# VectorE's order of work in the first relational convolution of a graph network

**Profiler page.** One profiled execution on the slowest core, in us unless ns is written; L12 is line 12 of the kernel. 1 busy time (PEld: TensorE's weight loads), 2 busy tenths in 40 slices (PEclk: granted clock), 3 DMA queues, 4 the chain that ended last, 5 costly groups with the idle time before them and its releaser, 6 DMA issues.

```text
span 7382.3 us, 95103 instructions
## 1 busy us (share of the span) xinstructions
PE 5100.1 (69%) x35932; PEld 3189.8 (43%) x35932; DVE 2881.2 (39%) x8139; ACT 1023.3 (14%) x2385; POOL 3605.2 (49%) x3575
## 2 busy tenths in 40 slices
PE   2777699945555555555555346888888868888888
PEld 1455466623333333333333233444444544454444
DVE  5767651145555555555555221111111211111112
ACT  2444430011111111111111000000000000000000
POOL 4000000065556555555555664666666556666665
PEclk6888899956566666666666667999999989999999
DMA  2222225433333333333333333445445444444443
GB/s 73 120 86 86 114 100 226 185 116 101 98 101 98 101 97 98 107 89 109 91 107 93 87 96 129 150 156 173 148 158 160 143 153 137 142 142 141 139 145 103
DMA packets 428468, 904.12 MB, mean 122 GB/s; under 512 B 71170, under 2 KB 335116, under 8 KB 406124
## 3 DMA queue, kind: packets, MB, share of 16 engines
q0 software_dynamic: 169216, 348.44, 17.6%
q1 hardware_dynamic: 129028, 454.04, 16.9%
q10 hardware_dynamic: 129768, 95.53, 4.1%
HBM read 692.22 MB, written 205.05 MB: 122 GB/s over the span
## 4 chain that ended last, share of the span: by engine, by line
PE 44%; DVE 18%; issue 8%; another core or an unknown queue 7%; DVEq 1%; DMA 1%; SPq 0%; ACT 0%; POOL 0%; POOLq 0%
PE bank L1450 22%; PE bank L1408 9%; PE bank L1428 5%; DVE rel_hot L1679 4%; DVE stage L1560 4%; DVE lo_dense_hot L1678 3%; PE bank L1412 2%; PE bank L1495 2%; PE bank L1473 2%; DVE sums L1691 1%; DVE scaled L1730 1%; DVE type_scaled L1730 1%; DVE sums L1737 1%; PE bank L1521 0%
## 5 line engine op out<-in xcount | busy, mean ns | idle before, releaser
L1395 POOL DMA_INDIRECT messages<-table,src_rows x2552 | 2621.1, 1027 | 1773.1 <-PE bank L1412 802.7
L1450 PE MATMUL bank<-slices,pieces 128*128 128x384 fp8e4 x10290 | 1982.9, 337 | 366.4 <-issue 352.3
L1450 PEld LDWEIGHTS bank<-slices,pieces 128*128 128x128 bf16 x10290 | 990.6, 100 | 1206.3 <-issue 701.7
L1428 PE MATMUL bank<-rel_hot,lo_dense_hot 128*128 128x240 bf16 (+1 forms) x2688 | 651.6, 362 | 1093.3 <-DVE stage L1560 1013.5
L1395 POOL DMA_INDIRECT messages<-table,rel_rows x940 | 900.2, 958 | 557.1 <-issue 252.4
L1691 DVE TENSOR_TENSOR sums<-sums,bank 128x120 f32 x873 | 236.6, 271 | 2292.0 <-remote 1841.9
L1408 PE MATMUL bank<-group_hot,messages 128*128 128x120 bf16 x10476 | 911.3, 252 | 251.3 <-issue 132.9
L1408 PEld LDWEIGHTS bank<-group_hot,messages 128*128 128x128 bf16 x10476 | 817.7, 118 | 379.4 <-issue 227.4
L1428 PEld LDWEIGHTS bank<-rel_hot,lo_dense_hot 128*128 128x128 bf16 x2688 | 213.7, 111 | 1449.2 <-DVE stage L1560 1227.9
L1558 ACT CAST stage<-bank 128x500 fp8e4<-128x500 f32 x672 | 387.1, 576 | 2117.6 <-PE bank L1428 1992.0
L1377 POOL IOTA iota_rel_i<- 128x490 int32 x1 | 1.4, 1394 | 1355.0 <-DMA table<-typed_rows 1355.0
(11 more groups left out here) (251 smaller groups left out, 3656.5 us busy)
## 6 DMA issues: line engine op xcount, KB each, us to landing
slices<-relations_d SPq DMA_DIRECT2D x70, 1200.0 KB
slices<-relations_d SPq DMA_DIRECT2D x70, 1152.0 KB
adjacency_d<-adjacency SPq DMA_DIRECT2D x15, 4704.0 KB, 14.5
adjacency<-adjacency_d SPq DMA_DIRECT2D x15, 4704.0 KB, 14.9
relations_d<-stage ACTq DMA_DIRECT2D x84, 500.0 KB
messages<-table,src_rows POOLq DMA_INDIRECT x2552
relations_d<-stage ACTq DMA_DIRECT2D x84, 480.0 KB
inverse<-inverse_d SPq DMA_DIRECT2D x52, 640.0 KB
```

The costliest lines, as they stand in the source:

```text
L1395: pool.indirect_dma_start(messages[:, i % MESSAGES, t, 0:ROWS[v]], None, GATHERED[v], bass.IndirectOffsetOnAxis(ap=rows[:, e:e + 1], axis= ...
L1428: mm = pe.matmul(bank[REL_BANKS[n]][:, q * width:(q + 1) * width], lo_dense_hot[:, b % 2, m + q, :], hot, start=True, stop=True)
L1450: mm = pe.matmul(bank[DENSE_BANKS[K % 2]][:, 0:CHUNK], pieces[M % PIECE_RING][:, tile % PIECE_TILES, piece * P:(piece + 1) * P], slice_of_ ...
```

**Timings so far.**

| what | before |
|---|---|
| time, median of 3 runs | 7379.1 us (7373.52 to 7383.02) |
| profiled execution: time / span | 7384.1 us / 7382.3 us |
| PE busy, whole span | 5100.1 us (69%) |
| DVE busy, whole span | 2881.2 us (39%) |
| POOL busy, whole span | 3605.2 us (49%) |
| ACT busy, whole span | 1023.3 us (14%) |
| stretch with the first convolution's builds, 1535 to 4067 us | PE 1457.6, DVE 1445.1, POOL 1443.8, ACT 458.3 us busy of 2532 |
| granted TensorE clock in that stretch | 0.63 to 0.65 of full speed |

**Task.**

```python
def rgcn_conv(x, src, dst, etype, W, root, bias):
    seg = dst * R + etype
    agg = jax.ops.segment_sum(x[src], seg, num_segments=n * R)
    cnt = jax.ops.segment_sum(ones, seg, num_segments=n * R)
    agg = where(cnt > 0, agg / maximum(cnt, 1.0), 0.0).reshape(n, R, -1)
    return jnp.einsum('nrd,rdk->nk', agg, W) + x @ root + bias

x = _layernorm(x + sage(relu(sage(x))))          # 128 features, mean over all edges of a node
h = jnp.concatenate([x, node_emb[node_type]], axis=-1)
h = jax.nn.relu(rgcn_conv(h, ..., W1, root1, b1))
h = jax.nn.relu(rgcn_conv(h, ..., W2, root2, b2))
h = jax.nn.relu(rgcn_conv(h, ..., W3, root3, b3))
x = _layernorm(x + h)
```

**Change tried.** In the loop of the first convolution on VectorE, the copy of couple `couple_at(half - 1)` now comes first in each half tick; before, it came behind the group's one-hots, `add` and, in even half ticks, the batch's one-hots. The batch's one-hots are made in odd half ticks, behind the copy, where they were made in even ones, behind `add`. The number of instructions, their operands and the other engines' programs stay as they were.

```diff
                 for half in range(plan.end):
+
+                    if v == 0 and 0 <= couple_at(half - 1) < COUPLES:
+                        evict(vec, 1, couple_at(half - 1))
                     if half % 2 == 0 and half < plan.half_ticks:
                         i = GROUPS_BEFORE[v] + half // 2
                         if i + LEAD < GROUPS_BEFORE[CONVS]:
                             onehots(i + LEAD)
                         add(v, half // 2)
-                    if v == 0 and half % 2 == 0 and 0 <= half // 2 - REL_TICK < REL_BATCHES:
+                    if v == 0 and half % 2 == 1 and 0 <= half // 2 - REL_TICK < REL_BATCHES:
                         if half // 2 == REL_TICK:
                             vec.wait_ge(dense_codes_in, 32)
                         dense_onehots(half // 2 - REL_TICK)
-                    if v == 0 and 0 <= couple_at(half - 1) < COUPLES:
-                        evict(vec, 1, couple_at(half - 1))
                     if half - 1 in plan.task_end:
                         dense_out(v, plan.task_end.index(half - 1))
                     if half in plan.step_at:
                         finish(v, *plan.step_at[half])
```

**Effect.** The edit saved 4.8% of the run time.

| | before | after |
|---|---|---|
| time, median of 4 runs | 7380.0 us (7373.5 to 7383.0) | 7028.0 us (7022.5 to 7033.0) |
| ratio, 95% interval | | 0.9524 (0.9507 to 0.9540) |
| profiled span | 7382.3 us | 7027.7 us |
| first to last copy of VectorE in the builds | 2531.2 us, 7.53 us a tick | 2182.9 us, 6.50 us a tick |
| TensorE busy in that stretch, granted clock | 1457.5 us, 0.64 | 1292.9 us, 0.74 |

The account below looks back on a forecast made before the run. A ring of waits between TensorE and VectorE bounds the builds; shortened to 5.2 us a tick beside gathers of 5.2, estimated 5.75. The gain, 336 x (7.53 - 5.75), about 600 us, gives 6785 us, between 6640 and 6950.

Parts of the forecast that it names:

- The ring of waits: First convolution's builds: TensorE and VectorE wait for each other in turn, no engine is full; 7.53 us a tick before.
- a plain tick: Builds, from one `type_sums` to the next: 6.42 us before, about 4.1 us after 1.68 and 0.64 us come off.
- the windows' finishing: Builds: VectorE scales the sums while TensorE waits 8.22 us for a copy; 1.1 us a tick, forecast to stay.
- The sum: Builds: about 4.1 us plus 1.1 us for the windows lets TensorE and VectorE take about 5.2 us a tick.
- GpSimd as the rival limit: Builds: GpSimd's gathers take 1.30 us each, 5.2 us for four, and become the rival limit; no chance given.
- a loss of 0.55 us: Builds: two limits of 5.2 us with six buffers between them don't overlap wholly; estimated 5.75 us a tick.

**Why the prediction was right in direction and wrong in size.**

**The ring of waits was the limit, and the change shortened it: right.** TensorE waited for VectorE's copies and VectorE for TensorE's matmuls in turn. For a tick (one group of gathers and the two couples built beside it) the prediction took 1.68 us of one-hots and one copy of 0.64 us off a plain tick of 6.42 us, to about 4.1. A plain tick of the changed kernel measured 4.34 us. With the windows' finishing added the prediction let the ring take 5.2 us a tick; with the gathers cut to a quarter, so that GpSimd had time to spare (it waited for TensorE for 1207 us), the mean tick was 4.80 us. So the ring was overestimated, not underestimated. The sum left out the clock: with shorter idle times TensorE's granted clock in the stretch with the builds was 0.90 there, most of it at 2.4 GHz, where it was 0.64 before, most of it at 1.2, and TensorE's busy time fell from 1457 to 1116 us.

**Each part alone: it is the sum of both only in part.** With the copy moved alone the kernel took 7115 us, with the one-hots moved alone 7169 us, with both 7028 us, from 7384 or 7380: 269 and 215 us apart, 352 together.

**GpSimd as the rival limit: the right rival, the term mis-sized.** This is the step that failed. GpSimd's gathers feed the ring. The prediction put four gathers at 5.2 us a tick (1.30 us each), let them and a ring of 5.2 us overlap with a loss of 0.55 us, an estimate that it worked out from no row, and said 5.75 us a tick. Measured were 6.50 us, and 0.75 us x 336 ticks are 252 us, about the miss of 243 us. Two things were wrong in that term:

- GpSimd's own time was 1471.6 us busy and 366.0 us of issue for 1343 gathers in the stretch, 1.37 us each, 5.47 us for four.
- The other 1.0 us a tick is GpSimd waiting for TensorE (203.3 us, and 147.6 us with no releaser named, 351 us in 336 ticks) while VectorE and ScalarE wait for TensorE as well. The prediction took the two limits as a pace against a pace, with six buffers to smooth them. In fact they were coupled: while the gathers ran without a pause, a group's completion came late to all its readers, mostly until GpSimd had run into its full lead of six groups and stopped. Groups that reached a free VectorE over 1 us after TensorE's recorded end (held groups, in what follows) rose from 1 to 108, and VectorE's time in them from 4 to 407 us.

**The main cause of the measured outcome.** The new order took about 920 us off the ring of VectorE and TensorE (7.53 to 4.80 us a tick over 336 ticks, the latter with one gather a group), and the gathers gave 571 us of it back: with one gather a group instead of four in the same stretch the changed kernel took 6447 us instead of 7028, while the kernel before, with the same gathers left out, took 7374 us instead of 7384. What remains is the 352 us that were measured. Three gathers a group gave 5.32 us a tick (on a second chip), so the step comes mostly with the fourth, where GpSimd's time (5.47 us) passes the ring's.

**What isn't settled.** That the holds come with the stream of gathers is shown by the kernels that cut it (VectorE's wait with no named releaser 385, 98 and 6 us for four, three and one gathers), and that the length of GpSimd's lead hardly matters by halving it (6.47 us a tick). A long run of gathers isn't all that it takes: in the changed kernel 82 of the 94 groups that ended over 7.5 us into one were held, and with the one-hots moved alone 48 of 165. Nor are holds tied to the gathers being the longer limit: with the copy moved alone a tick took 6.75 us, over the 5.47 us of four gathers, and VectorE's wait with no named releaser was 94 us. That the end of the run ends a hold is not shown, since GpSimd stops for the held group itself. By which path gathers hold up a finished group is open too: descriptors, rows and semaphore writes of a gather were only cut together. TensorE's recorded ends can't decide it, since they are modelled. The Trainium skill's page "Perfetto Trace Analysis", section "Per-engine timelines", says so of the tensor engine: the recorded end is estimated, and the write's acknowledgement and the semaphore update come after it. By that, the trace agrees: in the changed kernel a group with a recorded end of 2341.05 us reached its three readers at 2348.4 to 2348.6. The semaphore events say a little more: the group's completion and the next two of TensorE came 0.04 us apart, although two pairs of matmuls lie between them and the matmuls of a pair start 0.12 us apart in the records. So the matmuls had been done and only their completions were late.

**What to carry to other kernels.**

When a change shortens a ring of waits, set beside it the engine that feeds it, with its measured time per item and its present idle time: here GpSimd's wait of 772 us in the stretch was the most that could be gained before it bound, and less than that came (348 us). Two limits of nearly one size were not a maximum here: with buffers between them and a shared engine that both wait for, the tick was 1.0 us over the slower of the two. Cutting the suspected feeder's work in both the old and the new kernel tells in two runs whether it is the new limit (6447 and 7374 us here) or a tax that was always paid.

**What the runs showed of the hardware.**

- A gather of 128 rows on GpSimd repeats every 1.25 us when nothing waits (2343.28, 2344.53, 2345.78) and took 1.37 us on average in the stretch.
- While gathers were issued without a pause, completions of TensorE reached VectorE, ScalarE and GpSimd up to 7 us after the recorded end of the matmuls, all at the same time, and then in a burst, 0.04 us apart. After the change 82 of 94 groups that ended over 7.5 us into such a run were held, and none of 37 that ended in a pause; before it, where 306 of 336 groups ended in a pause of GpSimd, one group in all was held.
- TensorE's granted clock in one and the same work was 0.64 at 7.53 us a tick, 0.74 at 6.50, 0.81 at 5.32 and 0.90 at 4.80. The length of the tick alone doesn't set it: with the one-hots moved alone it was 0.60 at 6.92 us a tick.
